# Evictions of the first batch's projections moved from VectorE to ScalarE

**Trace summary.** One profiled execution on the slowest core, in us unless ns is written; L12 is line 12 of the kernel. 1 busy time (PEld: TensorE's weight loads), 2 busy tenths in 40 slices (PEclk: granted clock), 3 DMA queues, 4 the chain that ended last, 5 costly groups with the idle time before them and its releaser, 6 DMA issues.

```text
span 1241.2 us, 22906 instructions
## 1 busy us (share of the span) xinstructions
PE 1157.2 (93%) x8396; PEld 849.4 (68%) x8396; DVE 862.0 (69%) x2259; ACT 759.4 (61%) x1550; POOL 484.2 (39%) x457
## 2 busy tenths in 40 slices
PE   5779999899999999999998999989999999899998
PEld 4768777667766767677776776767756666666666
DVE  8768875787758677585867767587685667586633
ACT  4755466566665555566675655656665555566684
POOL 0225544324343343534343343534434243424333
PEclk9899999999999999999999999999999999999999
DMA  5107011324231043313212133401422033302011
GB/s 150 31 21 223 5 60 53 94 94 120 77 86 44 12 138 115 96 52 103 86 53 69 35 108 116 115 26 65 136 81 66 10 99 124 103 10 62 15 40 51
DMA packets 71535, 94.48 MB, mean 76 GB/s; under 512 B 9984, under 2 KB 57984, under 8 KB 71424
## 3 DMA queue, kind: packets, MB, share of 16 engines
q1 hardware_dynamic: 63760, 86.54, 22.9%
q10 hardware_dynamic: 7664, 6.49, 1.7%
HBM read 48.57 MB, written 44.04 MB: 75 GB/s over the span
## 4 chain that ended last, share of the span: by engine, by line
PE 66%; DVE 20%; DMA 6%; issue 3%; ACT 3%; POOL 2%; SPq 1%; POOLq 0%; DVEq 0%; ACTq 0%
PE bank L950 21%; PE bank L1088 10%; PE bank L1127 10%; PE bank L1025 10%; PE bank L1056 8%; DVE bank L857 4%; PE bank L1005 4%; DVE MX L855 4%; DMA QF<-in_L_attn_encodings 3%; DMA QS<-qk_parts 2%; PE bank L1043 2%; DVE A L908 2%; PE bank L1015 1%; DVE A L902 1%; POOL A L629 1%
## 5 line engine op out<-in xcount | busy, mean ns | idle before, releaser
L699 ACT ACTIVATE PR<-bank 128x512 f32<-128x512 f32 (+3 forms) x768 | 369.6, 492 | 343.9 <-PE bank L1056 340.3
L629 POOL TENSOR_TENSOR A<-A,U 128x512 f32<-128x512 f32 x128 | 167.8, 1311 | 399.5 <-DVE A L908 399.5
L857 DVE CUSTOM_DVE_ANT_0 bank<-bank,causal 128x128 f32<-128x128 f32 (+3 forms) x512 | 248.9, 493 | 79.7 <-PE bank L1025 77.2
L1025 PE MATMUL bank<-KS,QS 96*128 96x512 bf16 (+3 forms) x768 | 238.2, 332 | 39.2 <-DVE MX L857 16.7
L1056 PE MATMUL bank<-QS,KS 99*128 99x512 bf16 (+3 forms) x768 | 253.6, 336 | 2.4 <-ACT PR L699 1.1
L1127 PE MATMUL bank<-WD,HI 128*128 128x256 f32 x1024 | 250.6, 311 | 3.5 <-POOL LO L634 3.1
L950 PE MATMUL bank<-xT,WG 128*128 128x256 f32 x1536 | 250.9, 302 | 1.7 <-DVE xT L816 1.7
L950 PE MATMUL bank<-xT,WU 128*128 128x256 f32 x1536 | 249.1, 301 | 0.4 <-ACT WU L655 0.4
L950 PEld LDWEIGHTS bank<-xT,WG 128*128 128x128 f32 x1536 | 211.7, 193 | 26.3 <-issue 14.0
L950 PEld LDWEIGHTS bank<-xT,WU 128*128 128x128 f32 x1536 | 208.9, 191 | 19.5 <-issue 9.4
L855 DVE TENSOR_REDUCE MX<-bank 128x1 f32<-128x512 f32 x256 | 175.8, 687 | 62.1 <-PE bank L1025 60.7
(11 more groups left out here) (108 smaller groups left out, 1172.7 us busy)
## 6 DMA issues: line engine op xcount, KB each, us to landing
KS<-qk_parts SPq DMA_DIRECT2D x30, 384.0 KB, 5.7
QS<-qk_parts SPq DMA_DIRECT2D x30, 384.0 KB, 6.9
qk_parts<-PX SPq DMA_DIRECT2D x28, 384.0 KB, 2.6
head_outputs<-OD SPq DMA_DIRECT2D x32, 256.0 KB, 2.0
qk_parts<-PX SPq DMA_DIRECT2D x28, 256.0 KB, 3.0
xn_parts<-PX SPq DMA_DIRECT2D x12, 512.0 KB, 3.5
xT<-xn_parts ACTq DMA_DIRECT2D x12, 512.0 KB, 3.8
res<-in_L_attn_encodings SPq DMA_DIRECT2D x20, 256.0 KB, 3.3
```

The source lines that it names most:

```text
L629: nc.gpsimd.tensor_tensor(A[:, i % 2, :], A[:, i % 2, :], U[:], ALU.mult).then_inc(product, 1)
L699: nc.scalar.activation(PR[:, t % 2, h, 0:512 - off], wbank[use % 2][:, 0:512 - off], ACT.Exp, scale=0.25).then_inc(w_free, 1)
L857: nc.vector.tensor_tensor_reduce(out=bank[:, 0:w], in0=bank[:, 0:w], in1=causal[:, 512 - w:], scale=1.0, scalar=LOWEST, op0=ALU.add, op1=A ...
L1025: last = nc.tensor.matmul(dst[:, 0:k1 - k0], QS[0:KS_ROWS, g % 2, h, qb * P:(qb + 1) * P], KS[0:KS_ROWS, g % 2, h, k0:k1], start=True, sto ...
```

**Starting point.**

- time, median of 3 runs: 1243.27 us (1237.98 to 1244.61)
- profiled execution: its time, its span: 1242.95 us, 1241.2 us
- PE busy: 1157.2 us (93%)
- DVE busy: 862.0 us (69%)
- ACT busy: 759.4 us (61%)
- POOL busy: 484.2 us (39%)

**Computes.**

```
xn  = layernorm(x)
qkv = xn @ w_attn + b_attn                # 16 heads of 16
att = softmax(causal(q k^T / 4)) v @ w_proj + b_proj
ffn = (gelu(xn Wg^T) * (xn Wu^T)) Wd^T    # 2048 wide, 4-bit weights with scales, unpacked first
out = x + att + ffn
```

**Change tried.** ScalarE copies the first batch's four early chunks of queries and keys (adding the bias) and its eight chunks of values out of the banks. Each reader engine now counts its own reads: `v_copied` for ScalarE, `v_free` for VectorE; a wait for a use goes to the counter of the engine that reads it. All other uses of the ring stay on VectorE.

```diff
+    by_scalar = [u for u in vring if u[0] in ("qk", "v") and u[1] == 0 and (u[0] == "v" or u[2] < 4)]
+    by_vector = [u for u in vring if u not in by_scalar]
...
+        ring_uses = list(vring)
+        turn = {u: n + 1 for uses in (by_scalar, by_vector) for n, u in enumerate(uses)}
+        from_scalar = set(by_scalar)
+
+        def taken(eng, s):
+            eng.wait_ge(v_copied if s in from_scalar else v_free, turn[s])
...
+                elif s in from_scalar:                    # ScalarE
+                    if s[0] == "qk":
+                        m, which, c = qk_chunk(s[2])
+                        if s[2] == 0:
+                            act.wait_ge(bqk_loaded, 16)
+                        wait(act, part3, s[2] - 1)
+                        act.wait_ge(v_full, vring[s] + 1)
+                        nc.scalar.activation(QF[:, s[2] % 2], bank_of(s)[:, :], ACT.Identity,
+                                             bias=bqk[:, 2 * which + m:2 * which + m + 1]).then_inc(v_copied, 1)
+                    else:
+                        act.wait_ge(v_full, vring[s] + 1)
+                        nc.scalar.activation(V1[:, s[2], :, 0:HD], bank_of(s)[:, 0:H].rearrange("p (h d) -> p h d", d=HD),
+                                             ACT.Copy).then_inc(v_copied, 1)
...
                 elif s[0] == "qk":                        # VectorE
-                    if b == n == 0:
-                        dve.wait_ge(bqk_loaded, 16)
+                    if s in from_scalar:
+                        continue
...
                 elif s[0] == "v":                         # VectorE
-                    if b:
-                        dve.wait_ge(values_done, (b * NG - 1) * WSTEPS + 4 + j + 1)
+                    if s in from_scalar:
+                        continue
+                    dve.wait_ge(values_done, (b * NG - 1) * WSTEPS + 4 + j + 1)
...
-                    wait(pe, v_free, use - 1)             # TensorE, before it fills a bank
+                    if use > 1:
+                        taken(pe, ring_uses[use - 2])
```

More of the change, by code:

```diff
@@ L380, in build @@
         bias_added = sem("bias_added")
-        v_full, v_free, w_full, w_free = (sem(n) for n in ("v_full", "v_free", "w_full", "w_free"))
+        v_full, v_free, v_copied, w_full, w_free = (
+            sem(n) for n in ("v_full", "v_free", "v_copied", "w_full", "w_free"))
         part1, rest1, part2, part3 = (sem(n) for n in ("part1", "rest1", "part2", "part3"))
@@ L506, in _ @@
                     b, u = s[1:]
-                    sp.wait_ge(v_free, vring[s] + 1)
+                    taken(sp, s)
                     sp.dma_start(xn_dram[b, u], PX[:].bitcast(f32).rearrange("p s (k t) -> p s k t", k=KT)).then_inc(xs_stored, 16)
@@ L576, in _ @@
                     if b < B - 1:
-                        sp.wait_ge(v_free, vring[("project", b, 2 * u + 1)] + 1)
+                        taken(sp, ("project", b, 2 * u + 1))
                     else:
@@ L613, in _ @@
                     if j == 0:
-                        pool.wait_ge(v_free, vring[("fold_bias", 0)] + 1)
+                        taken(pool, ("fold_bias", 0))
                     wait(pool, x_ready[n % RING], 16 * (n // RING + 1))
@@ L678, in _ @@
                     act.dma_start(xT[:, :, :, u * UNIT:(u + 1) * UNIT].bitcast(f32), xn_dram[b, u]).then_inc(xt_ready[u], 16)
+                elif s in from_scalar:
[11 more added lines that the diff above has]
+                                             ACT.Copy).then_inc(v_copied, 1)
                 elif s[0] == "qk_first":
                     b, n = s[1:]
-                    act.wait_ge(v_free, vring[("qk", b, n)] + 1)
+                    taken(act, ("qk", b, n))
                     if b or n >= 4:
@@ L862, in _ @@
                     b, g = s[1:]
-                    dve.wait_ge(v_free, vring[("scores", b, g, GH - 1, len(CHUNKS) - 1)] + 1)
+                    taken(dve, ("scores", b, g, GH - 1, len(CHUNKS) - 1))
                     nc.vector.tensor_reduce(NM[:], MX[:], AX.X, ALU.max, negate=True).then_inc(maxima_done, 1)
@@ L873, in _ @@
                     nc.vector.tensor_tensor(MR[:], src, MT[:, 0, :], ALU.subtract).then_inc(v_free, 1)
-                    dve.wait_ge(v_free, vring[s] + 1)
+                    taken(dve, s)
                     nc.vector.tensor_copy(MT[:, 1, :], MR[:]).then_inc(mr2, 1)
@@ L939, in tokens_ready @@
                 if b == 0:
-                    pe.wait_ge(v_free, vring[("ln_turn", 0, u)] + 1)
+                    taken(pe, ("ln_turn", 0, u))
                 else:
@@ L1062, in _ @@
                         pe.wait_ge(packed, ((B - 1) * NU * NG + (NG - 1) * GH) * 16)
-                        pe.wait_ge(v_free, len(vring))
+                        pe.wait_ge(v_free, len(by_vector))
                         pe.wait_ge(w_free, len(wring))
@@ L1081, in _ @@
                     if g == 0 and half == (0 if j < 4 else 1):
-                        pe.wait_ge(v_free, vring[("v", b, j)] + 1)
+                        taken(pe, ("v", b, j))
                     if diagonal:
```

**Forecast.** The prediction took VectorE to set the pace while batch 0 is projected, with TensorE not yet saturated. Its terms, 1243.3 - 3 - 1 + 0.5, were given as about 1239.5 us, range 1233.5 to 1246.

**Outcome.** The edit hardly moved the run time (-0.4%).

| | before | changed |
|---|---|---|
| median | 1242.51 us (20 runs, 1237.98 to 1248.33) | 1238.26 us (20 runs, 1233.44 to 1243.38) |
| ratio of times, 95% interval | | 0.996 (0.9946 to 0.9974) |
| profiled execution: time, span | 1242.95 us, 1241.2 us | 1236.05 us, 1234.3 us |

The change takes 4.25 us off the median, 0.34%; the ratio in the table puts it at 0.4%. In a later comparison the same kernel took 1237.84 us against 1244.93: ratio 0.9949 (0.9932 to 0.9965). Each ratio in this document is to runs of the kernel before that were made beside it, whose median moved between 1240 and 1245 us. Single runs of one kernel spread over some 10 us, so the size of each part is read from the traces, inside the stretch that was changed.

A forecast was written before the change was run, and what follows sets the result against it.

The forecast's parts named there:

- VectorE set the pace of the first batch's projections: Between about 78 and 111 us, TensorE not yet saturated: VectorE sets the pace, busy 9.32 us from 80 to 90.
- The copies' 3.2 us come off the path ahead of the turns, about 3 us of gain.: Before the second pair of turns: two query/key and four value copies leave VectorE, so the turn comes about 3 us earlier.
- The lower clock behind TensorE's wait partly goes, about 1 us.: TensorE, 90 to 100 us: the 2.56 us wait mostly closes, so the 0.83 clock may partly go, perhaps another microsecond.
- Twelve operations on ScalarE, 0.6 and 0.35 us each.: Added ScalarE copies: 0.6 us for queries and keys, 0.35 for values, 5.2 us where it is over half idle.
- ScalarE works in order and may hold other work behind a wait, 0.5 us taken off.: On ScalarE in batch 0's projections: it can hold a bank or delay a tanh behind a wait; 0.5 us off the gain.
- An earlier start is kept to the end.: After the projections: batch 0's scores follow at once, bounded by VectorE, so an earlier start should last; no separate size.

**Why the prediction was right, and what it left out.**

The time came out within its range, 1233.5 to 1246 us: 4.25 us faster on the median where 1243.3 - 1239.5 = 3.8 were forecast. How near the number came is partly luck. The range holds the kernel before itself (1242.51 us), the terms as written add up to 1239.8, and one step that was passed over was offset in part by another that was set too small. The main cause is the one that was named: VectorE set the pace of the first batch's projections, and taking its copies away brings the turns of the last token units forward. The stretch from the first projection product to a score after it shrank from 37.06 to 31.71 us. The terms, one by one:

- *The copies' 3.2 us come off the path ahead of the turns, about 3 us of gain.* Right for the two turns together. With the copies moved to ScalarE but every wait of VectorE kept, the two turns ended 3.09 us earlier than before. The first of them came only 2.21 us earlier: of the six copies that the 3.2 us count, the fourth of values stands behind it (at 92.20 us, the turn at 91.18), and the next VectorE row starts 0.67 us after a copy of queries or keys and 0.33 after one of values, so the five ahead of it hold VectorE for 2.33 us by these rows. The rest is the wait of 0.86 us for the fourth value copy, between the turns, which is gone.
- *VectorE's wait.* Left out. The sum counted a copy by its duration and passed over the 5.55 us that VectorE stood still in front of the first one, with normalisation behind it that needed nothing from that bank. With all copies left on VectorE and eight normalisation steps put ahead of that wait, the turn came 1.60 us earlier; on top of the moved copies the waits were worth 1.85 us, 4.94 in place of 3.09. It is far less than 5.55 because VectorE then waits for later projections instead, and because in the changed kernel TensorE has become the limit: its turn follows at once on the work before it. The Trainium skill, "PSUM — Partial Sum Buffer", section "Engine vs sequencer instructions", says that the queues of ScalarE, VectorE and GpSimd are strictly first in, first out. The trace agrees: moments that started at 80.97 us behind that copy started at 73.43 without it.
- *The lower clock behind TensorE's wait partly goes, about 1 us.* The size was right inside the stretch: 1.2 to 1.3 us between the turns and the last values' products. That it went because of the change is not shown: it stood there in two of two profiles of before and none of two after, but with all but the first copy moved it stayed away although TensorE waited 1.95 us, and every profile without it shows a lower clock at about 70 us instead, ahead of the stretch and of the first step that was brought forward.
- *Twelve operations on ScalarE, 0.6 and 0.35 us each.* Nearly. The copy with the bias takes 0.69 us and that of values 0.38 to 0.39. The Trainium skill, "ScalarE: Activation LUTs", section "What ACT_TABLE_LOAD costs", gives 186 ns and 0.833 ns an element for an activation, and some 93 ns more when the bias is a pointer operand; an estimate by that page is 0.71 and 0.40 us, and the trace agrees. ScalarE was over half idle in the kernel before, as the prediction says, busy 8.37 us of 20 from 80 to 100 us; in the changed kernel it is busy 15.71 us there, in part because later work has come forward.
- *ScalarE works in order and may hold other work behind a wait, 0.5 us taken off.* The mechanism fits and the term was too small: 0.9 us. In the changed kernel ScalarE waits 1.03 us for the last values, and the chain of waits runs through what stands behind that copy. The chain of the changed kernel, with start, length and what it ran through:

```profile
98.11 0.73 PE bank L1043 x6
98.83 0.02 issue
98.85 0.02 ACT V L703
...
99.13 0.44 ACT HI L747
...
99.65 0.62 ACT PR L715
100.28 0.49 ACT G L731
100.76 0.49 ACT A L733
...
101.28 0.51 DVE A L929
101.79 0.91 issue
102.70 0.29 DVE bank L884
```

The feed-forward conversion (HI), a split of keys and two evictions follow the value copy one by one, then VectorE's cube (A), and only then the first scores' maxima. VectorE's cube before and in the changed kernel:

```profile
107.59 1.12 DVE L902 SCALAR_TENSOR_TENSOR A<-A,G 128x512 f32<-128x512 f32 x1 [1.36 <-ACT A L707]
...
101.28 1.50 DVE L929 SCALAR_TENSOR_TENSOR A<-A,G 128x512 f32<-128x512 f32 x1 [2.23 <-ACT A L733]
```

Counted from the start of the last values' products, the cube starts 2.74 us after them before and 3.34 in the changed kernel, and the maxima 3.79 and 4.76: 0.60 us of the delay come through ScalarE, and the rest lies in the cube, which takes 1.50 us in place of 1.12. From the last values' products to the later score it takes 11.75 us in each of the four profiles with the last value copy on ScalarE (11.76 in one of them) and 10.81 to 10.85 in the four with it on VectorE. So 0.9 us of the gain were handed back, most of it by the same kind of wait that the change had taken from VectorE. No run puts that last copy alone back, so its part is read from the chain and from these eight profiles.
- *An earlier start is kept to the end.* It is, for the whole change: ScalarE's steps some 90, 300 and 425 us after the first projection are 5.42, 5.38 and 5.27 us ahead of the same steps before, counted from that projection. The profiled spans differ by 6.9 us, which is more than the stretch's 5.35; the rest is within the scatter of single runs and is not read as an effect. Smaller gains did not all last: with the first copy alone moved, 1.78 us at the later score were 0.24 at some 425 us.

The sum in the stretch is 3.1 for the copies, 1.85 for the waits, 1.3 that goes with the clock, from whatever cause, less 0.9 given back: 5.35 us. The prediction's terms gave 3.5; what is missing is the wait, while the errors of the other terms cancel. The two timed comparisons, 0.26 to 0.54% and 0.35 to 0.68% faster, hold 5.35 us (0.43% of 1242.5); the first of them would hold 3.5 us too, the second would not (0.28%), so it is the trace that sizes the terms.

**What to carry to other kernels.**

In this kernel a copy on an engine that works in order cost its duration and also a part of the wait in front of it (1.6 to 1.85 us of 5.55), for everything behind it that needed neither: look at the idle time ahead of the moved instruction and ask what stood ready there. Then ask the same of the engine that takes the copy; here 0.9 us of 6.3 were handed back behind a value copy, though ScalarE was busy only 7.67 us of ten from 90 to 100 us and 5.20 in the next ten. Where runs scatter by 10 us, a change of 5 us is measured between two landmarks of the trace around it. The later score repeated here to 0.01 us, while the first score, which can wait for a transfer, repeated only to 0.76; so a second profile of each kernel comes first.

**What was not expected of the hardware.**

Steps of VectorE on four columns a partition, 0.16 us elsewhere, took up to 1.29 us while GpSimd ran. Timeline of the changed kernel:

```profile
83.17 1.30 POOL L642 TENSOR_TENSOR A<-A,U 128x512 f32<-128x512 f32 x1 [5.70 <-DVE A L935]
83.20 1.29 DVE L828 SCALAR_TENSOR_TENSOR OP<-OP 128x4 f32<-128x4 f32 x1
```

The Trainium skill, "SBUF — State Buffer", section "🔬 SBUF: two separate sides", says that VectorE and GpSimd share one pair of ports, which one of them holds for a whole instruction; of VectorE's instructions this concerns those in a two-port mode or with two inputs in SBUF, and this step has two. The trace fits it: VectorE's step ends with GpSimd's multiplication, at 84.49 and 84.47 us. Such steps stand on VectorE's way to the turn before (1.12 and 1.07 us) and after alike, so they explain little of the difference there. The cube behind the last values fits the same pattern: it ends 0.55 us after GpSimd's instruction before (108.71 and 108.16 us) and 0.56 after it in the changed kernel (102.78 and 102.22), where it met the next one in GpSimd's order. That is a part of what was given back, and no run isolates it.
